# One key stack instead of two, its transfers moved on POOL's queue, and the softmax inverse's transfers moved from ACT's queue to SP's

### What does this kernel compute?

```python
x = x + einsum('btd,nd->btn', z_rot - z, U)              # block 0, once
...
ada = silu(cond) @ W_ada + b_ada                          # blocks 1 to 3
shift_a, scale_a, gate_a, shift_f, scale_f, gate_f = split(ada, 6)
h = layernorm(x) * (1 + scale_a) + shift_a
q, k, v = split_heads(h @ W_qkv + b_qkv)                  # H = 16, 18 channels each
attn = softmax(q @ k.T * 18 ** -0.5)
x = x + gate_a * ((attn @ v) @ W_proj + b_proj)
h = layernorm(x) * (1 + scale_f) + shift_f
x = x + gate_f * (gelu(h @ W_fc1 + b_fc1) @ W_fc2 + b_fc2)
```

### Which lines change?

The key stack has one buffer, so all key transfers stand behind `mlp_low` and the next norm's deviation on POOL. The first six now wait until the fifth unit of shifted scores is done with the stack, the last six until the eighth. The store and the four spreading loads of the inverse are issued by SP behind its query transfers, no longer by ACT between its GELUs. With one stack the loop's body is one pass.

```diff
 # POOL
-                if after:
-                    first_keys(it + 1, 1 - odd)
                 if before:
                     mlp_low(it - 1)
                 if after_next:
                     inverse_deviation(0, it + 2)
                 if after:
-                    last_keys(it + 1, 1 - odd)
+                    first_keys(it + 1)
+                    last_keys(it + 1)
...
+            def first_keys(it, first=False):
                 pool.wait_ge(s_qk_lo, QK_USES * it + QK_USES)
                 pool.sem_inc(s_tick[1], 1)
+                if not first:
+                    pool.wait_ge(s_st, 8 * it - 3 + PRE)
+                    pool.sem_inc(s_tick[1], 1)
...
+            def last_keys(it, first=False):
+                if not first:
+                    pool.wait_ge(s_st, 8 * it + PRE)
+                    pool.sem_inc(s_tick[1], 1)
...
 # ACT
                     for n in range(2, UP_USES):
                         gelu(it - 1, n)
-                        if n == 2:
-                            store_inverse(it)
-                        if n == 3:
-                            spread_inverse(it, (0, 1))
-                    spread_inverse(it, (2, 3))
                     load_table(ACT.Exp)
-                else:
-                    store_inverse(it)
-                    spread_inverse(it, range(4))
...
 # SP
+            def spread_inverse(it):
+                hold(s_inv, it + 1)
+                sp.dma_start(dram["inv_scratch"].rearrange("i (j e) -> (i j) e", e=32), inv_few[:, :]).then_inc(s_inv_st, 16)
+                hold(s_inv_st, 16 * it + 16)
+                for i in range(4):
+                    sp.dma_start(inv_sum[32 * i:32 * i + 32, :, :].rearrange("d h t -> d (h t)"),
+                                 dram["inv_scratch"][i].partition_broadcast(32)).then_inc(s_inv_ld, 16)
...
                 if after:
                     stacks(it + 1)
                 if at(b, 0):
                     raw_weights("w_up", up_raw[:, :, :], l, s_up, UP_USES * it + PRE, 0)
+                spread_inverse(it)
                 if after:
                     negated_maxima(it + 1)
...
 # every engine's loop
-                with engine.Fori(1, B // 2 - 1) as n:
-                    half_step(l, 2 * n, 0)
-                    half_step(l, 2 * n + 1, 1)
+                with engine.Fori(2, B - 2) as b:
+                    half_step(l, b)
```

More of the change, by code:

```diff
@@ L368, in constant_stacks @@
                     .then_inc(early["s_init"], 1)
-                A(k_stack[:, :, :, :].rearrange("p n u t -> p (n u t)"), one[:, 0:1].to_broadcast([P, H * T]), ACT.Copy)\
+                A(k_stack[:, :, :].rearrange("p u t -> p (u t)"), one[:, 0:1].to_broadcast([P, H // 2 * T]), ACT.Copy)\
                     .then_inc(early["s_kinit"], 1)
@@ L1023, in layers @@
         x_hat = sb("x_hat", [P, 2, MOD_WIDTH])
-        k_stack = sb("k_stack", [P, 2, H // 2, T], F32R)
+        k_stack = sb("k_stack", [P, H // 2, T], F32R)
         v_sb = sb("v_sb", [P, 2, H, 32])
@@ L1246, in whole_run @@
         def whole_run(engine, prologue, half_step, epilogue):
-            def loop(l):
-                half_step(l, 1, 1)
-                with engine.Fori(1, B // 2 - 1) as n:
-                    half_step(l, 2 * n, 0)
-                    half_step(l, 2 * n + 1, 1)
-                half_step(l, B - 2, 0)
-                half_step(l, B - 1, 1)
             prologue()
-            half_step(0, 0, 0)
+            half_step(0, 0)
             with engine.Fori(0, L - 1) as l:
-                loop(l)
-                half_step(l + 1, 0, 0)
-            loop(L - 1)
+                half_step(l, 1)
+                with engine.Fori(2, B - 2) as b:
+                    half_step(l, b)
+                half_step(l, B - 2)
+                half_step(l, B - 1)
+                half_step(l + 1, 0)
+            half_step(L - 1, 1)
+            with engine.Fori(2, B - 2) as b:
+                half_step(L - 1, b)
+            half_step(L - 1, B - 2)
+            half_step(L - 1, B - 1)
             epilogue()
@@ L1349, in prologue, with half_step @@
                 negated_maxima(0)
-            def half_step(l, b, odd):
+            def half_step(l, b):
                 it = l * B + b
@@ L1438, in prologue, with half_step @@
                 pool.wait_ge(s_kinit, 1)
-                first_keys(0, 0)
-                last_keys(0, 0)
+                first_keys(0, first=True)
+                last_keys(0, first=True)
                 low_weights("w_out", 0)
                 attention_low(1)
-            def half_step(l, b, odd):
+            def half_step(l, b):
                 it = l * B + b
@@ L1488, in add_attention @@
                     tt(x_one[:, t, :], x_mid[:, t, :], gated[:, t, :], ALU.add).then_inc(s_x_one, 1)
-            def first_keys(it, odd):
+            def first_keys(it, first=False):
                 pool.wait_ge(s_qk_lo, QK_USES * it + QK_USES)
                 pool.sem_inc(s_tick[1], 1)
+                if not first:
+                    pool.wait_ge(s_st, 8 * it - 3 + PRE)
+                    pool.sem_inc(s_tick[1], 1)
                 for j in range(3):
                     for par in range(2):
-                        head_into_stack(pool, k_stack[:, odd], j, par, K_PARTS[j], slice(0, 5), PAIR + HD * par, slice(0, 5), s_key_a)
-            def last_keys(it, odd):
+                        head_into_stack(pool, k_stack, j, par, K_PARTS[j], slice(0, 5), PAIR + HD * par, slice(0, 5), s_key_a)
+            def last_keys(it, first=False):
+                if not first:
+                    pool.wait_ge(s_st, 8 * it + PRE)
+                    pool.sem_inc(s_tick[1], 1)
                 for j in range(3):
                     for par in range(2):
-                        head_into_stack(pool, k_stack[:, odd], j, par, K_PARTS[j], slice(2, 5), 2 * PAIR + HD * par, slice(5, 8), s_key_b)
+                        head_into_stack(pool, k_stack, j, par, K_PARTS[j], slice(2, 5), 2 * PAIR + HD * par, slice(5, 8), s_key_b)
             def mlp_low(it):
@@ L1634, in high_o @@
                     evict(o_att[0][:, half, :], o_full[:, half, :], ACT.Copy).then_inc(s_o_hi, 1)
[L1636 to L1645, removed]
             def gelu(it, n):
@@ L1819, in values, with score_units @@
                 last.then_inc(s_v_ps, 1)
-            def score_units(it, u, odd):
+            def score_units(it, u):
                 if u == 0:
@@ L1836, in score_units @@
                             last = mm(scores[v % 2][:, par, qt, :], q_stack[r, v, qt * P:(qt + 1) * P],
-                                      k_stack[r, odd, v, :], start=True, stop=True, tile_position=(R * par, 0))
+                                      k_stack[r, v, :], start=True, stop=True, tile_position=(R * par, 0))
                     last.then_inc(s_score, 1)
@@ L1848, in maxima_transposes, with shifted_units @@
                 last.then_inc(s_max_ps, 1)
-            def shifted_units(it, u, odd):
+            def shifted_units(it, u):
                 if u == 0:
@@ L1859, in shifted_units @@
                             r = slice(R * par, R * par + HEAD_ROWS + 1)
-                            last = mm(scores[v % 2][:, par, kt, :], k_stack[r, odd, v, kt * P:(kt + 1) * P],
+                            last = mm(scores[v % 2][:, par, kt, :], k_stack[r, v, kt * P:(kt + 1) * P],
                                       q_stack[r, v, :], start=True, stop=True, tile_position=(R * par, 0))
@@ L1933, in prologue, with half_step @@
                 for u in range(0, 8, 2):
-                    score_units(0, u, 0)
-            def half_step(l, b, odd):
+                    score_units(0, u)
+            def half_step(l, b):
                 it = l * B + b
@@ L1949, in half_step @@
                     qk_tiles(it + 1, 0, m_between=before)
-                shifted_units(it, 0, odd)
+                shifted_units(it, 0)
                 if after:
@@ L1953, in half_step @@
                     qk_tiles(it + 1, 2, m_between=before)
-                shifted_units(it, 2, odd)
+                shifted_units(it, 2)
                 if before:
@@ L1957, in half_step @@
                 weighted_values(it, 0)
-                shifted_units(it, 4, odd)
+                shifted_units(it, 4)
                 weighted_values(it, 1)
@@ L1963, in half_step @@
                     values(it + 1, 0)
-                shifted_units(it, 6, odd)
+                shifted_units(it, 6)
                 m = it - 1
@@ L1978, in half_step @@
                         if after and n == 3:
-                            score_units(it + 1, 0, 1 - odd)
+                            score_units(it + 1, 0)
                         up(m, n)
                 elif after:
-                    score_units(it + 1, 0, 1 - odd)
+                    score_units(it + 1, 0)
                 if after_next:
@@ L1988, in half_step @@
                     if after and n % 2 == 0:
-                        score_units(it + 1, n + 2, 1 - odd)
```

(1 more changed line is left out.)

### What does the profiler show before the change?

How to read it: one execution, slowest core, us unless ns; L and a number is a source line. 1 busy time by engine, 2 the same in 40 slices (tenths; PEclk the granted TensorE clock), 3 DMA queues, 4 the chain that set the end, 5 groups by cost and what they waited for, 6 DMA issues and landing times. The chain is left out here.

```text
span 2229.5 us, 51288 instructions
## 1 busy us (share of the span) xinstructions
PE 1974.0 (89%) x17367; PEld 1677.8 (75%) x17367; DVE 1200.8 (54%) x2735; ACT 1173.4 (53%) x2026; POOL 1170.3 (52%) x1511
## 2 busy tenths in 40 slices
PE   5785699999999998799999999998899999999987
PEld 2554588887887877678887888877788888888876
DVE  6873555455455564555455554564555455454541
ACT  3333455556556555455556556555555556556552
POOL 1003556556556555656556556555756556556543
PEclk9896799999999999899999999999999999999998
DMA  6442423323323233423323333223423323333220
GB/s 184 108 134 83 136 81 97 91 68 105 86 74 105 75 93 101 134 83 95 90 71 106 85 85 95 74 87 98 127 75 94 89 71 104 87 85 96 74 75 24
DMA packets 113215, 207.62 MB, mean 93 GB/s; under 512 B 46212, under 2 KB 62722, under 8 KB 112046
## 3 DMA queue, kind: packets, MB, share of 16 engines
q1 hardware_dynamic: 62766, 127.30, 20.0%
q0 software_dynamic: 25296, 49.71, 7.8%
q10 hardware_dynamic: 25040, 29.18, 4.8%
HBM read 99.51 MB, written 20.82 MB: 54 GB/s over the span
## 5 line engine op out<-in xcount | busy, mean ns | idle before, releaser
L2084 DVE TENSOR_REDUCE maxima<-scores 128x4 f32<-128x1024 f32 x384 | 455.9, 1219 | 548.1 <-PE scores L1836 548.1
L1899 PE MATMUL mlp_ps<-h_mlp,w_up 128*128 128x256 f32 (+1 forms) x3024 | 413.8, 290 | 30.0 <-POOL h_mlp L1396 25.5
L1899 PEld LDWEIGHTS mlp_ps<-h_mlp,w_up 128*128 128x128 f32 (+1 forms) x3024 | 375.5, 191 | 68.5 <-issue 51.0
L1396 POOL TENSOR_TENSOR hidden<-g_full,hidden 128x512 fp32r<-128x512 f32 (+1 forms) x240 | 281.0, 1179 | 272.5 <-ACT hidden L1658 272.2
L1750 PE MATMUL mlp_ps<-w_down,hidden 128*128 128x288 f32 x2592 | 421.6, 319 | 0.0
L1610 ACT ACTIVATE probs<-scores 128x1024 f32<-128x1024 f32 x384 | 372.2, 1023 | 84.0 <-PE scores L1860 80.7
L1750 PEld LDWEIGHTS mlp_ps<-w_down,hidden 128*128 128x128 f32 x2592 | 389.5, 207 | 12.3 <-issue 0.2
L1284 POOL DMA_DIRECT2D k_stack<-qk x576 | 315.4, 556 | 154.9 <-DVE qk L2060 145.4
L1396 POOL TENSOR_TENSOR o_att<-o_full,o_att 128x512 fp32r<-128x512 f32 x96 | 121.8, 1290 | 350.0 <-ACT o_att L1634 350.0
L1657 ACT ACTIVATE g_full<-mlp_ps 128x512 f32<-128x512 f32 (+1 forms) x240 | 133.4, 556 | 186.2 <-PE mlp_ps L1899 107.2
L1634 ACT ACTIVATE o_att<-o_full 128x512 fp32r<-128x512 f32 x96 | 59.2, 632 | 273.1 <-DVE o_full L2096 273.1
(11 more groups left out here) (230 smaller groups left out, 2692.4 us busy)
## 6 DMA issues: line engine op xcount, KB each, us to landing
q_stack<-qk SPq DMA_DIRECT2D x288, 90.0 KB
k_stack<-qk POOLq DMA_DIRECT2D x288, 90.0 KB, 2.8
inv_sum<-inv_scratch ACTq DMA_DIRECT2D x192, 128.0 KB, 2.6
k_stack<-qk POOLq DMA_DIRECT2D x288, 54.0 KB, 3.0
x_mid<-out_x SPq DMA_DIRECT2D x48, 288.0 KB, 4.3
out_x<-x_out SPq DMA_DIRECT2D x48, 288.0 KB, 3.2
x_in<-out_x SPq DMA_DIRECT2D x47, 288.0 KB, 3.9
q_stack<-qk SPq DMA_DIRECT2D x144, 54.0 KB
```

What stands on the lines that cost most here:

```text
L1396: tt(out, full, high.bitcast(F32), ALU.subtract).then_inc(signal, 1)
L1899: last = mm(up_bank[n % 2][:, (m % 2) * T:(m % 2 + 1) * T], w[:, m * P:(m + 1) * P], h, start=count == 0, stop=count == 6)
L2084: nc.vector.tensor_reduce(out=maxima[:, :, :, u].rearrange("p q r -> p r q"), in_=scores[u % 2][:, :, :, :], axis=AX.X, op=ALU.max).then_i ...
```

### How fast was the old version?

| what | value |
|---|---|
| profiled execution | 2231.38 us, span 2229.5 us |
| TensorE granted clock, mean | 0.944 |
| PE busy | 1974.0 us (89%) |
| DVE, ACT, POOL busy | 1200.8, 1173.4, 1170.3 us (54, 53, 52%) |
| DMA, mean | 93 GB/s |
| one issue of a key transfer on POOL | 556 ns, x576 |
| a key transfer, issue to landing | 2.8 and 3.0 us |
| a transfer that spreads the inverse, issue to landing | 2.6 us |

### Did it help?

The edit saved 4.5% of the run time.

The changed kernel takes 2135.8 us (median of 4 runs, 2134.62 to 2136.57) where the kernel before takes 2236.28 us (4 runs); the ratio is 0.9545 with a 95% interval of 0.9496 to 0.9594. The profiled execution took 2136.57 us, its span is 2134.9 us, and the mean granted clock rose from 0.944 to 0.963.

What follows compares the result with a forecast made beforehand. PE was taken to bound the kernel. Savings of 1.6 + 1.4 + 0.5 = 3.5 us a pass over about 43 passes made 150 us, less 10 us for weight-load passes and small new waits: 2090 us, range 2068 to 2145.

Steps and rivals of the forecast that it cites:

- The hole's size: PE's idle time ahead of the down products, waiting for the last GELU: 1.6 us a pass, to be closed.
- The clock term: On the 18 down products after PE's idle wait: granted clock 0.58, 4.07 us against 2.66, 1.4 us more a pass.
- What is added lies beside the path: POOL's later key issues and SP's inverse transfers delay nothing; the first six keys land about 2 us before the scores.

### Why was the prediction right in direction and main cause, and 46 us too low?

The forecast was 2090 us with a range of 2068 to 2145; the kernel takes 2135.8 us. The gain is 100 us where 140 were forecast on a base 6 us lower.

**Main cause.** Before, ACT held its fourth and fifth GELU behind the transfers of the softmax inverse: it waited for DVE's reciprocals, issued the store, and later issued two loads, while the up products were already finished. PE then stood idle ahead of the down products, 76.5 us in total, and ran many of them at a lower clock; after the change the wait is 2.1 us. Moving these transfers alone to SP, with the keys left as they were, gave 2120.1 us where the kernel before took 2239.6 us on that chip (ratio 0.9456). Leaving them on ACT but behind the last GELU gave 2120.1 us as well, so it is the order in ACT's queue that mattered.

**The hole's size was right.** The prediction put 1.6 us a pass on it, 69 us over 43 passes; 74.4 us went.

**The clock term was counted in too many passes.** The prediction put 1.4 us on each of 43 passes, 60 us, because the clock was 0.58 in the pass it read. The down products' busy time fell by 39.0 us (421.6 to 382.6). The kernel before has 33 regular passes (the third to the fourteenth of each block, without three in which POOL stalls), each with a hole of 1.4 to 1.8 us. In 21 of them the granted clock fell to 0.50 behind the hole, and they took 40.8 to 41.0 us; in the other 12 it stayed at 1.00, and they took 39.2 to 40.3 us. The size was right where the clock fell: 18 down products took 4.08 us in a long pass and 2.55 us in a short one. The timeline of PE in the kernel before, in a long pass and in two short ones:

```profile
1115.06 0.40 PE L1908 MATMUL mlp_ps<-b_down,ones_l 128*128 128x288 f32 x1 [1.56 <-ACT hidden L1658]
1115.29 4.08 PE L1750 MATMUL mlp_ps<-w_down,hidden 128*128 128x288 f32 x18
...
769.92 0.40 PE L1908 MATMUL mlp_ps<-b_down,ones_l 128*128 128x288 f32 x1 [1.46 <-ACT hidden L1658]
770.15 2.55 PE L1750 MATMUL mlp_ps<-w_down,hidden 128*128 128x288 f32 x18
...
993.75 0.40 PE L1908 MATMUL mlp_ps<-b_down,ones_l 128*128 128x288 f32 x1 [1.80 <-ACT hidden L1658]
```

and the windows behind these three holes (length, busy of PE, PEld, DVE, ACT, POOL, clock, DMA), with a stretch at the lower clock alone as the second row:

```profile
1114.90:1119.30 4.40, 4.24 (x20) 4.09 (x20) 0.76 (x1) 1.59 (x3) 0.73 (x1) 0.61 0.28 85
1116.20:1118.20 2.00, 2.00 (x10) 2.00 (x9) 0.00 (x0) 0.50 (x2) 0.00 (x0) 0.50 0.08 18
769.90:774.40 4.50, 4.48 (x35) 4.18 (x36) 1.95 (x3) 1.49 (x2) 0.73 (x1) 1.00 0.27 87
993.60:998.60 5.00, 4.85 (x38) 4.56 (x39) 2.15 (x3) 1.58 (x3) 0.74 (x1) 1.00 0.27 75
```

The clock is 0.61 on the mean behind the hole of 1.56 us and 1.00 behind those of 1.46 and 1.80 us, so the hole's length alone does not decide it.

The Trainium skill, "TensorE: Matmul & The Clock Gate", Part 1, says that the activity monitor's window is free-running and does not start with the kernel. By that, like holes may or may not meet it, which agrees with these rows, though no run here varied that phase alone.

**"What is added lies beside the path" is the step that failed.** Putting the first six key transfers behind the low half of the MLP's input on POOL ("late keys") was to close a wait of 0.5 us a pass and to cost nothing. The low half did stop waiting (25.5 to 3.4 us in total). But the late keys took back more than that, in three places.

First, the prediction had the first six key transfers land about 2 us ahead of the scores. PE waited for key transfers in 26 passes, 13.3 us, and in none before. The first six are now issued next to the last six and beside SP's query transfers; their median from issue to landing rose from 2.8 to 3.2 us. But PE waits for the last of the six and not for the median one: in all 26 passes the wait ended with the sixth, 4.2 to 5.7 us behind its issue. In the kernel before the sixth took 4.6 us in the median already, where nothing waited for it. This is POOL's issue and PE's wait in one pass of the changed kernel, and the landing times of its twelve key transfers:

```profile
1021.08 6.06 POOL L1283 DMA_DIRECT2D k_stack<-qk  x12
...
1028.93 0.74 PE L1831 MATMUL scores<-k_stack,q_stack 54*128 54x256 f32 x8 [0.27 <-DMA k_stack<-qk]
...
DMA to landing us min/median/max: 2.8/3.5/5.1
```

Second, POOL's list between the low half and the hidden layer has no slack left for longer passes. In a block's first pass POOL also converts weights there, and begins the hidden layer's low half 25.3 us into the pass where it was 22.6 us before. In such a pass PE waits 3.80 us for a GELU that in turn waits for POOL, the granted clock is 0.50 in the 2 us behind that, and first passes are 46.37 us long on the mean against 42.57. With only the inverse moved to SP the mean is 44.62, so about half of this loss is the late keys'; the other half comes with the move to SP. With the inverse on ACT behind the GELUs it is 42.63 (three passes of 40.6 to 45.1). On SP the inverse's store stands behind a large weight load in that pass: in the changed kernel it is issued at 868.98 us and the four loads only at 874.01, 5.0 us later, where a regular pass has 1.5 us. With only the inverse moved PE then waits 5.2 to 5.5 us ahead of the projection in two of these passes, against 2.0 and 2.9 us before. How much of that is the order in SP's queue, and how much the weight load's share of the DMA engines, no run separates.

Third, POOL stalls amid its key issues in three passes, in every kernel here at the same place of its list, with four issues of the pass left. It idled 2.3 to 2.9 us there before and 4.5 to 5.7 us after. The POOL timeline of such a pass, of the kernel before:

```profile
720.44 2.00 POOL L1284 DMA_DIRECT2D k_stack<-qk  x4 [2.60 <-issue]
722.45 2.53 POOL L1396 TENSOR_TENSOR hidden<-g_full,hidden 128x512 fp32r<-128x512 f32 x2
```

and the same pass of the changed kernel, POOL and PE:

```profile
696.76 2.00 POOL L1283 DMA_DIRECT2D k_stack<-qk  x4 [5.12 <-issue]
698.78 5.73 POOL L1405 TENSOR_TENSOR hidden<-g_full,hidden 128x512 fp32r<-128x512 f32 x5
...
701.28 1.15 PE L1894 MATMUL mlp_ps<-h_mlp,w_up 128*128 128x256 f32 x7 [3.47 <-ACT hidden L1661]
```

Before, the stall ended in time for the hidden layer; now it pushes five low halves together and PE waits 3.47 us. These three passes take 42.66 us against 37.76 with the keys left early, 4.9 us each.

This third place is the dearest. Against the kernel with only the inverse moved, the changed kernel loses 14.7 us in these three passes, 5.2 us in the three first passes and 2.3 us in the 33 regular ones together (37.88 against 37.81 us each): there the closed wait and the new waits for keys cancel.

**The sum by what was measured.** The hole 74.4, the clock 39.0 and the low half 22.1 us make 135.5 us. Taken back are 22.1 us of waits for GELUs between the up products (2.9 to 25.0), 13.3 for key transfers, 7.9 ahead of the projection (18.6 to 26.5), and 6.5 us on the up products' busy time (413.8 to 420.3). That leaves 85.7 of the 94.6 us by which the profiled span is shorter; where the other 9 us lie stays open. The 7.9 us are not the late keys': that wait is 27.9 us with only the inverse moved and 15.0 us with only the keys late. The prediction had set aside 10 us for all that is taken back, where 50 were needed; its other large miss, 21 us, is the clock.

**Late keys, as a part.** With the inverse moved, two stacks and the keys early the kernel took 2120.1 us; with the first six keys put behind the low half it took 2144.4 us on the same chip. With the inverse left between the GELUs the late keys and the one stack gave 2227.2 us against 2239.6, half a per cent faster. That did not come from the waits: the low half's 22.1 us were taken back by 19.4 us more of waits for GELUs and 9.8 us for keys, and what fell was the down products' busy time, by 12.0 us, as the clock fell behind the hole in 18 passes instead of 28. So the key part saved nothing on PE's waits in either place, and costs about 1% once the hole is gone. That one stack and a one-pass loop are neutral rests on 0.9545 against 0.9562 with two stacks.

### What carries over to other kernels?

Here ACT both computed and issued transfers, and its GELUs stood behind every wait that a transfer needed, at 76.5 us of idle PE. Look for an activation whose input was long ready and whose queue held a transfer's wait, and move that wait behind the last piece of work that PE is waiting for, on the same queue or another. Before issues are put late in an engine's list to close a small regular wait, look at the longest list that this engine has in any pass, not only at the regular one: here 0.5 us a pass was won, the waits for the transfers took the same back, and 20 us more were lost in six passes of 48. And when a step waits for a group of transfers, take the time of the last to land, not the median. When a lower clock behind a hole enters a sum, read it in several passes, since the same hole did not always bring it.

### What did the hardware show that was not expected?

Holes of PE of 1.4 to 1.8 us, at the same place of the program, were followed by a granted clock of 0.50 in 21 of 33 regular passes and by 1.00 in the other 12, the one of 1.80 us among these. A hole of 0.4 to 0.5 us ahead of the up products stood in nearly all passes with only the inverse moved. The clock behind it stayed at 1.00 in the regular passes, which took 37.8 us, as the regular passes of the changed kernel do without this hole.

POOL stalled for 2.2 to 5.9 us amid its transfers in the same three passes of all six kernels, always with four key issues of the pass left, some 190 POOL transfers apart: 2.2 to 3.2 us in the three kernels with the first six keys early, 4.5 to 5.9 us in the three with late keys. That it goes by the number of transfers issued is what these places suggest. DVE did next to nothing in the stalls of the kernel before, so it is not the one in the way; what POOL waits for there was not tried and stays open.
